# Self attention: the copy that shifts the values by one token, split into 112 and 15 partitions

### What is the reference?

```python
q, k, v = (_heads(q), _heads(k), _heads(x))
scores = jnp.einsum('bhqd,bhkd->bhqk', q, k) * scale
scores = jnp.where(causal, scores, -jnp.inf)
y_ar = jnp.einsum('bhqk,bhkd->bhqd', jax.nn.softmax(scores, axis=-1), v)
e = v[:, :, 1:, :] - y_ar[:, :, :-1, :]
q2 = q[:, :, 1:, :]
k2 = _heads(x[:, :-1] @ w_k2.T + b_k2)
qa = -jax.nn.leaky_relu(-q2 * scale, negative_slope=0.02)
ka = jax.nn.sigmoid(k2 * scale * 0.02)
ma = jnp.einsum('bhqd,bhkd->bhqk', qa, ka)
ma = jnp.where(jnp.tril(jnp.ones((t - 1, t - 1), dtype=bool)), ma, 0.0)
y_ma = jnp.einsum('bhqk,bhkd->bhqd', ma, e)
```

### What was edited?

The copy of 127 partitions is issued as two copies, one of 112 partitions and one of 15. The semaphore `shifted` is raised by four copies per element and no longer by three, and the two waits count accordingly. Data, sources and destinations are otherwise the same.

```diff
--- before.py
+++ after.py
@@ -81,6 +81,8 @@
         WIDE = 2 * P
         MASKED = -1e30
         SLOPE = 0.02
+        SHIFTS = 4
+        EVEN = P - DMA
         QA_RING, KA_RING = 2, GROUPS
 
         STEPS = [(0, (0, 1)), (0, (2, 3)), (1, (0, 1)), (1, (2, 3))] + [(i, (h,)) for i in (2, 3) for h in range(GROUP)]
@@ -252,7 +254,8 @@
                 def shift(b):
 
                     at_least(sp, s["ma_done"], TT * GROUPS * b)
-                    sp.dma_start(e[0:P - 1, :, :], v[1:P, :, :]).then_inc(s["shifted"], DMA)
+                    sp.dma_start(e[0:EVEN, :, :], v[1:EVEN + 1, :, :]).then_inc(s["shifted"], DMA)
+                    sp.dma_start(e[EVEN:P - 1, :, :], v[EVEN + 1:P, :, :]).then_inc(s["shifted"], DMA)
                     sp.dma_start(e[P - 1:P, 0:TT - 1, :], v[0:1, 1:TT, :]).then_inc(s["shifted"], DMA)
                     sp.dma_start(e[P - 1:P, TT - 1, :], v[P - 1:P, TT - 1, :]).then_inc(s["shifted"], DMA)
 
@@ -848,7 +851,7 @@
                         dve.wait_ge(s["w_turned"], KT)
                     else:
                         dve.wait_ge(s["pv_done"], TT * GROUPS * b)
-                        dve.wait_ge(s["shifted"], 3 * DMA * b)
+                        dve.wait_ge(s["shifted"], SHIFTS * DMA * b)
                     dve.tensor_copy(v[:, :, :], rows[:, :, :]).then_inc(s["v_kept"], 1)
 
                 def low_x(b, k, place):
@@ -910,7 +913,7 @@
                 def make_e(b, c, at):
                     place = use(*at, "y")
                     filled(dve, place)
-                    dve.wait_ge(s["shifted"], 3 * DMA * (b + 1))
+                    dve.wait_ge(s["shifted"], SHIFTS * DMA * (b + 1))
                     cols = slice(c * P, (c + 1) * P)
                     dve.tensor_tensor(e[:, :, cols], e[:, :, cols], p_work[:, place[0], :].rearrange("p (j f) -> p j f", j=TT), ALU.subtract)\
                         .then_inc(work_read[place[0]], 1)
```

### What did one profiled run look like?

One profiled execution on the slowest core, in us unless ns is written; L12 is line 12 of the kernel. 1 busy time (PEld: TensorE's weight loads), 2 busy tenths in 40 slices (PEclk: granted clock), 3 DMA queues, 4 the chain that ended last, 5 costly groups with the idle time before them and its releaser, 6 DMA issues. The chain is left out here.

```text
span 3220.9 us, 42946 instructions
## 1 busy us (share of the span) xinstructions
PE 2698.7 (84%) x15280; PEld 1720.5 (53%) x15280; DVE 1877.6 (58%) x2685; ACT 1228.9 (38%) x2120; POOL 452.2 (14%) x592
## 2 busy tenths in 40 slices
PE   7785959596886959586899999899998969999999
PEld 5454536363554535354445545455454437888887
DVE  6573636465563737355767777777777734334332
ACT  4342414242342415222455554555555422222221
POOL 1131312122131313131010010100101000000000
PEclk8897979798998979797999999999999969999999
DMA  3110201111111101013111111111111131100000
GB/s 101 34 30 21 57 20 41 40 40 34 39 32 35 40 20 47 20 34 111 45 52 48 47 43 43 61 54 46 43 46 43 40 114 53 43 27 26 26 31 22
DMA packets 62486, 140.93 MB, mean 44 GB/s; under 512 B 9112, under 2 KB 10136, under 8 KB 57240
## 3 DMA queue, kind: packets, MB, share of 16 engines
q1 hardware_dynamic: 62352, 138.97, 14.2%
HBM read 71.05 MB, written 25.17 MB: 30 GB/s over the span
## 5 line engine op out<-in xcount | busy, mean ns | idle before, releaser
L1800 DVE TENSOR_REDUCE xa_negmax<-xa_p_query 128x1 f32<-128x512 f32 x512 | 343.4, 688 | 180.5 <-PE xa_p_query L1460 174.4
L1645 ACT ACTIVATE xa_prob<-xa_p_key,xa_m_scale 128x512 f32<-128x512 f32 x512 | 335.6, 686 | 205.5 <-PE xa_p_key L1446 200.1
L469 PE MATMUL sa_p_key<-sa_qs,sa_ks 97*128 97x256 f32 (+2 forms) x512 | 151.5, 388 | 284.1 <-DMA sa_qs<-sa_negmax_t 274.2
L899 DVE TENSOR_REDUCE sa_negmax<-sa_p_query 128x1 f32<-128x384 f32 (+3 forms) x384 | 227.7, 597 | 198.9 <-PE sa_p_query L488 196.8
L469 PEld LDWEIGHTS sa_p_key<-sa_qs,sa_ks 97*128 97x128 f32 x512 | 84.0, 194 | 372.8 <-issue 276.4
L1446 PE MATMUL xa_p_key<-xa_qs,xa_ks 98*128 98x512 f32 x512 | 214.8, 451 | 48.0 <-ACT xa_prob L1645 45.4
L1460 PE MATMUL xa_p_query<-xa_ks,xa_qs 97*128 97x512 f32 x512 | 228.6, 451 | 31.3 <-DVE xa_negmax L1800 27.8
L871 DVE TENSOR_TENSOR sa_ks<-sa_ka,sa_ks 32x512 fp32r<-32x512 f32 x128 | 90.5, 707 | 267.1 <-ACT sa_ks L726 265.1
L755 ACT ACTIVATE sa_prob_even<-sa_p_key 128x512 f32<-128x512 f32 x192 | 103.1, 589 | 330.3 <-PE sa_p_key L469 330.3
L487 PE MATMUL sa_p_query<-sa_ks,sa_qs 96*128 96x256 f32 (+2 forms) x512 | 216.8, 455 | 6.8 <-issue 3.1
L1460 PEld LDWEIGHTS xa_p_query<-xa_ks,xa_qs 97*128 97x128 f32 x512 | 97.4, 191 | 191.9 <-DVE xa_negmax L1800 146.1
(11 more groups left out here) (227 smaller groups left out, 5957.5 us busy)
## 6 DMA issues: line engine op xcount, KB each, us to landing
sa_rows<-in_x SPq DMA_DIRECT2D x8, 1024.0 KB, 6.4
sa_qs<-sa_qs SPq DMA_DIRECT2D x32, 256.0 KB, 3.0
sa_ks<-sa_ks SPq DMA_DIRECT2D x32, 256.0 KB, 2.9
sa_res<-in_x SPq DMA_DIRECT2D x8, 1024.0 KB, 5.4
x<-sa_res SPq DMA_DIRECT2D x32, 256.0 KB, 3.3
xa_rows<-x SPq DMA_DIRECT2D x8, 1024.0 KB, 5.6
xa_v_next<-in_ctx SPq DMA_DIRECT2D x8, 1024.0 KB, 5.3
xa_qs<-xa_qs SPq DMA_DIRECT2D x32, 256.0 KB, 2.9
```

The source lines that it names most:

```text
L469: mm = pe.matmul(p_key[:, n % 2, i * WIDE:i * WIDE + SEQ - start], ks[0:ROWS, slot, h, kt * P:(kt + 1) * P], qs[0:ROWS, slot, h, start:SEQ ...
L899: dve.tensor_reduce(dst, src, AX_X, ALU.max, negate=True).then_inc(s["max_made"], 1)
L1645: act.activation(prob[:, n % P_RING, :], p_key[:, n % 2, :], ACT.Exp, scale=m_scale[:, 0:1]).then_inc(s["exp_made"], 1)
L1800: dve.tensor_reduce(negmax[:, h, qt:qt + 1], p_query[:, n % 2, :], AX_X, ALU.max, negate=True)\
```

### What were the times without the change?

| | us |
|---|---|
| median of 3 runs | 3208.98 |
| lowest, highest | 3208.28, 3211.84 |
| span of the profiled execution | 3220.9 |
| PE busy | 2698.7 (84%) |
| VectorE (DVE) busy | 1877.6 (58%) |
| ScalarE (ACT) busy | 1228.9 (38%) |
| GpSimd (POOL) busy | 452.2 (14%) |

### Did it help?

New time over old: 0.912, so faster.

The kernel takes 2931.68 us (2927.96 to 2933.46) against 3210.41 before (the median of four runs now): ratio 0.912, 95% interval 0.9099 to 0.9141. That is 279 us less, where 361 had been forecast, and the time lies 42 us above the top of the range.

The account below looks back on a forecast made before the run. The prediction took the queue carrying the shifting copy to bind self attention once per batch element. Eight holes of 47 us are 376, less 16 that come back: 3209 - 360 = 2849; predicted 2848 us, between 2822 and 2890.

Parts of the forecast that it names:

- the hole: Self attention, once per batch element: PE idles 36.44 us for the maxima behind the shifting copy; the change removes it in all eight.
- the copy wasn't spread, and 112 partitions would be: Shifting copy, self attention: 127 partitions aren't spread over the engines, about 42 us; 112, a multiple of 16, lands in about 6.
- a way to no gain at all: Shifting copy: one-partition shifts may be slow as such, so the hole stays, about 3216 us; the same 0.04, slower 0.01.
- a hole costs 46 to 47 us: Self attention: group with the hole 80.34 us, against 33 to 34 without; the wait plus slow PE behind it.
- what PE's slow restart costs: Behind the hole, PE starts slowly at granted clock 0.50; counted with the wait in the 46 to 47 us per hole.
- eight equal holes: Self attention: the hole goes in all eight batch elements, at 47 us each, 376 us in all.
- what stays: The 15 partitions, 5 us at the old rate, may hold the maxima back 1 to 4 us; 2 each, 16 in all.

### Why the forecast gain was right in kind and too large in size

**The main cause, shown.** The one copy of 127 partitions ran on about one of the sixteen DMA engines, and held back what came behind it in the queue: 42 us for 1016 KB, at a DMA share of 0.07 and 28 GB/s, while PE stood idle for the maxima (the hole). Issued as 112 and 15 partitions the same data moves at a share of up to 0.93 and 280 GB/s, PE waits 0.32 us in place of 36.44 for the maxima behind it, and the kernel goes from 3210 to 2932 us. That the number of partitions does it, and not size or count of the copies, was shown by two other splits: 113 and 14 gave 3175 us (share 0.07), 124 and 3 gave 3008 us (share 0.23). 113 and 127 have no divisor but one up to sixteen, 124 has 4, 112 has 16. The Trainium skill, "DMA: Bandwidth & Descriptors", section "Why a DMA increments its semaphore by 16 and not by 1", states that rule, the largest number up to 16 that divides the slowest dimension of both sides of the copy, with 127 partitions on one engine as its example; by the shares measured here, the traces agree with it for 127, 113, 124 and 112. A rule by powers of two would give these four the same numbers; against it stands that the share was 0.61 while the 14 partitions were copied beside the 113, where two engines and one would make 0.19.

**Right: the copy wasn't spread, and 112 partitions would be.** Also right: the hole is PE's wait for the maxima, and it goes altogether. The forecast also named a way to no gain at all, that a copy shifted by one partition is slow as such; the 280 GB/s refute it, for the shift is the same.

**Wrong: a hole costs 46 to 47 us.** This term carried most of the miss: the forecast was 2848 us (2822 to 2890), the time 2932. I took the group of four heads with the hole, 80.34 us from the maxima that ScalarE keeps to the next ones, and set it against 33 to 34 for a group without (the next one, the only one shown, took 34.37). But that group does more: it holds the output projection of the element before, 48 matmuls. With the hole gone it takes 42.65 us, and with the projection cut to one matmul in twelve as well, 32.57. So 10.1 of the 47 us are work that stays. The difference that the hole makes is 36 to 38 us in seven elements, mean 36.95; in the fourth it is 37.7, of which the wait is 36.1. In the seven elements the error is 7 x (47 - 36.95) = 70 us.

**Wrong: what PE's slow restart costs.** I let the lower granted clock behind the hole account for the 10 us between the wait of 36.44 and the 47. In the fourth element, from PE's first matmul behind the wait to the next kept maximum are 41.26 us before (635.07 to 676.33) and 39.71 after (498.21 to 537.92): the restart costs 1.6 us there, and 0.3 to 1.8 in the seven elements by the same working. The 10 us were the output projection, as above. The clock rows of before, for three stretches from the end of the wait, fit a small price: the granted clock is 0.50, then 0.79, then 1.00 within 15 us.

```profile
634.00:639.00 5.00, 3.93 (x11) 3.15 (x12) 0.99 (x2) 2.97 (x6) 0.00 (x0) 0.50 0.00 2
639.00:644.00 5.00, 4.53 (x20) 3.06 (x22) 3.02 (x5) 2.90 (x6) 0.78 (x2) 0.79 0.24 52
644.00:649.00 5.00, 5.00 (x38) 2.67 (x42) 2.05 (x4) 2.28 (x6) 0.77 (x2) 1.00 0.00 0
```

**Wrong: eight equal holes.** The first element has a shorter one. Before, there:

```profile
60.16 0.73 SPq L255 DMA_DIRECT2D sa_e<-sa_v  x1
...
80.41 0.52 SPq L273 DMA_DIRECT2D sa_qs<-sa_negmax_t  x1
...
103.43 1.22 PE L469 MATMUL sa_p_key<-sa_qs,sa_ks 97*128 97x512 f32 x2 [20.59 <-DMA sa_qs<-sa_negmax_t]
```

The copy takes 43 us from issue to PE's start here too, but in the first element no moving average of an element before holds it back, and it is issued 20 us ahead of the maxima, elsewhere 4. The gain there was 22.5 us, 24.5 less than reckoned. One relation fits all four splits (each in one of the later elements): PE's wait is the time from the first copy's issue to PE's start less the 6.5 us for which PE still had work:

| large part | issue to PE's start, us | PE's wait, us |
|---|---|---|
| 127 | 42.95 | 36.44 |
| 113 | 37.75 | 31.23 |
| 124 | 16.07 | 9.56 |
| 112 | 6.80 | 0.32 |

**Wrong, and small: what stays.** I gave back 2 us in each element, 16 in all, since the 15 partitions might hold the maxima back. They don't: of the wait 0.32 us is left. This error went the other way. Together, with the restart inside the 70: 70 + 24.5 - 16 = 79 us, beside the 82 between the forecast gain of 361 and the measured 279.

**What one other order of the queue was worth: nothing.** With the 127 partitions whole, but issued behind the maxima, the kernel took 3207 us against 3208. The wait moved to VectorE, which needs the shifted values a few us later (265 us over the eight elements), and to the next group's queries behind them in the queue. So the duration of the copy bound the kernel here too, and not just its place ahead of the maxima. Both waits end within a us of each other, and no run issued the copy earlier or from another queue; what that would be worth stays open.

### What carries over to other kernels?

Look at the number that stands first in a copy's shape: where it has no large divisor up to sixteen, as 127 or 113, split it so that the bulk has one, as 112 and 15; the sign in a profile is a copy many times slower than one of like size, at a DMA share near one sixteenth. To size a hole, take the wait itself, 36.4 us here, and not the difference between two groups of a loop, unless it is known that they do the same work; a first pass has other lead times and is reckoned by itself. Moving a slow copy behind one consumer doesn't help where the next one needs it too.

### What did the runs show of the hardware that I had not expected?

- The issuing queue itself stood still behind the slow copy (fourth element): 17.78 us on the issue of a small copy before, 13.30 us with 113 partitions, and 1.75 us with 112. The next copies could be issued only then, though they were small. Why the stop has this length isn't settled here.
- The stop of the queue was the smaller part of the hole. The copy of the maxima, 8 KB, was itself slow once it was issued: in the fourth element at 611.83 us, while PE started at 635.07. Its issue, and the times from issue to landing of all 32 such copies before:

```profile
611.83 1.31 SPq L273 DMA_DIRECT2D sa_qs<-sa_negmax_t  x1
DMA to landing us min/median/max: 1.8/1.8/23.3
```

With 112 and 15 partitions the longest was 2.6 us. So a small copy behind one that runs on a single engine was held up for 23 us though the DMA share was 0.07 for most of that time.

- 124 partitions, hardly fewer bytes than 127, moved at 85 GB/s (share 0.23) against 28 GB/s (share 0.07).
- An idle stretch of 36 us on PE with the granted clock at 0.50 (1.2 GHz) cost 1.6 us behind it, though ten projection matmuls there came some 0.43 us apart and not 0.23.
